# Attention scores of a macaron block: three score banks in strict turn, loops written out, and the scores for the maxima issued first

## The diff under test

The scores of bank number n, counted through all sequences (`bank_of`), use PSUM bank n % 3 of their kind, in place of the two tables; each product waits until the one three banks earlier has been taken. As 40 banks a sequence is not a multiple of three, the loops over pairs of sequences on TensorE, ScalarE and GpSimd are written out (6 sequences each). At each place TensorE waits for the bank of the maxima and issues its first product before it waits for the transposed one's bank; the second products follow in the order transposed, maxima (before: maxima, transposed).

```diff
-        S_USES = (0, 1, 2, 0, 1, 2, 0, 1, 2, 1)
-        S_SINCE = [next(d for d in range(1, BANKS) if S_USES[(k - d) % BANKS] == S_USES[k]) for k in range(BANKS)]
-        S_FREE = max(S_SINCE)
-
-        ST_USES = (2, 0, 1, 2, 1, 0, 1, 2, 0, 1)
-        ST_SINCE = [next(d for d in range(1, BANKS) if ST_USES[(k - d) % BANKS] == ST_USES[k]) for k in range(BANKS)]
-        ST_FREE = max(ST_SINCE)
+        FREE = 3
...
+        def bank_of(half, par, t, k):
+
+            return SEQ_BANKS * (2 * half + par) + BANKS * t + k
...
-                    yield nc.tensor.matmul(sm[S_USES[k]][:, col:col + width], qst[par][rows, h, i * P:(i + 1) * P],
+                    yield nc.tensor.matmul(sm[bank_of(half, par, t, k) % FREE][:, col:col + width], qst[par][rows, h, i * P:(i + 1) * P],
                                            kst[par][rows, h, 0:width], start=True, stop=True)
...
             def s_waits(half, par, t, k):
 
                 if k == 0:
                     pe.wait_ge(stacked[par][t], (half + 1) * STACK)
-                n = SEQ_BANKS * (2 * half + par) + BANKS * t + k
-                pe.wait_ge(s_taken, n + 1 + S_FREE - S_SINCE[k])
+                pe.wait_ge(s_taken, bank_of(half, par, t, k) + 1)
 
             def st_waits(half, par, t, k):
 
                 if k == 0:
                     pe.wait_ge(max_in[par][t], (half + 1) * MAX_LOADS)
-                n = SEQ_BANKS * (2 * half + par) + BANKS * t + k
-                pe.wait_ge(st_taken, n + 1 + ST_FREE - ST_SINCE[k])
+                pe.wait_ge(st_taken, bank_of(half, par, t, k) + 1)
...
             def both_banks(here, ahead, k):
 
                 here_products, ahead_products = st_products(*here, k), s_products(*ahead)
+                s_waits(*ahead)
+                s_last = next(ahead_products)
                 st_waits(*here, k)
                 st_last = next(here_products)
-                s_waits(*ahead)
-                s_last = next(ahead_products)
+                st_more = next(here_products, None)
                 s_more = next(ahead_products, None)
-                st_more = next(here_products, None)
+                (st_more or st_last).then_inc(st_psum, 1)
                 (s_more or s_last).then_inc(s_psum, 1)
-                (st_more or st_last).then_inc(st_psum, 1)
 
...
-            with pe.Fori(0, B // 2 - 1) as i:
+            for i in range(B // 2 - 1):
                 for n in range(STEPS, 3 * STEPS):
                     slot(*moved(i, 0, 0, n))
...
-                nc.scalar.activation(prob[t % 2][:, k * T:(k + 1) * T], st[ST_USES[k]][:, :], ACT.Exp,
+                nc.scalar.activation(prob[t % 2][:, k * T:(k + 1) * T], st[bank_of(half, par, t, k) % FREE][:, :], ACT.Exp,
                                      scale=SCALE).then_inc(st_taken, 1)
...
-            with act.Fori(0, B // 2 - 1) as i:
+            for i in range(B // 2 - 1):
                 for n in range(STEPS, 3 * STEPS):
                     slot(*moved(i, 0, 0, n))
...
-                    scores = sm[S_USES[k]][:, col:col + width]
+                    scores = sm[bank_of(half, par, t, k) % FREE][:, col:col + width]
...
-            with pool.Fori(0, B // 2 - 1) as i:
+            for i in range(B // 2 - 1):
                 window(*moved(i, 1, 0, 0)[:2])
                 window(*moved(i, 1, 0, STEPS)[:2])
```

More of the change, by code:

```diff
@@ L482, in st_products @@
                     h, rows = HG * (t % 2) + 2 * pair + hh, slice(row_tile(t), row_tile(t) + TILE)
-                    yield nc.tensor.matmul(st[ST_USES[k]][:, col:col + width], kst[par][rows, h, j * P:(j + 1) * P],
+                    yield nc.tensor.matmul(st[bank_of(half, par, t, k) % FREE][:, col:col + width], kst[par][rows, h, j * P:(j + 1) * P],
                                            qst[par][rows, h, j * P:T], start=True, stop=True)
@@ L640, in gate_start @@
                 if k == 2:
-                    pe.wait_ge(s_taken, SEQ_BANKS * B + S_FREE)
+                    pe.wait_ge(s_taken, SEQ_BANKS * B + FREE)
                 elif k == 5:
@@ L656, in _ @@
             slot(B // 2, 0, 0)
-            pe.wait_ge(st_taken, SEQ_BANKS * B + ST_FREE)
+            pe.wait_ge(st_taken, SEQ_BANKS * B + FREE)
             pe.wait_ge(max_sb, STEPS * B)
@@ L838, in slot @@
                         beside()
-            act.sem_inc(st_taken, ST_FREE)
+            act.sem_inc(st_taken, FREE)
             act.sem_inc(pv_taken, 1)
@@ L1004, in _ @@
                 dve.sem_inc(ffn[f]["taken"], 2)
-            dve.sem_inc(s_taken, S_FREE)
+            dve.sem_inc(s_taken, FREE)
             dve.sem_inc(qk_taken, 1)
@@ L1219, in split_maxima @@
                 m, rest, parts = row_max[:, t % 2], max_rest[:, t % 2], max_parts[:, t % 2]
-                pool.wait_ge(s_taken, BANKS * step + BANKS + S_FREE)
+                pool.wait_ge(s_taken, BANKS * step + BANKS + FREE)
                 pool.wait_ge(max_psum, step + 1)
@@ L1234, in select @@
                     banks = prob[t % 2][:, 5 * pair * T:(5 * pair + 5) * T]
-                    first = SEQ_BANKS * (2 * half + par) + BANKS * t + 5 * pair + ST_FREE
+                    first = SEQ_BANKS * (2 * half + par) + BANKS * t + 5 * pair + FREE
                     pool.wait_ge(st_taken, first + 2)
```

## The program it belongs to

```python
x = L0_attn_x                                   # 8 x 512 x 128, float32
x = x + 0.5 * ffn(layernorm(x))                 # 8 experts, the best 2 weighted
x = x + attn(layernorm(x))
x = x + 0.5 * ffn(layernorm(x))

def attn(x):
    q, k, v = split(x @ Wqkv.T)                 # 16 heads of 8 channels, rotated
    scores = einsum('bhqd,bhkd->bhqk', q, k) / sqrt(8)
    scores = where(causal, scores, -inf)
    p = softmax(scores)                         # over the keys
    return (p @ v) @ Wo.T
```

## The kernel as it stood

| what | value |
|---|---|
| time, median of 3 runs | 575.41 us (572.1 to 578.57) |
| the profiled execution's own time | 571.39 us |
| its span in the trace | 568.9 us |
| TensorE busy | 532.5 us, 94% |
| VectorE busy | 500.3 us, 88% |
| ScalarE busy | 367.0 us, 65% |
| GpSimd busy | 241.8 us, 43% |

### One profiled run, no edit

One profiled execution on the slowest core, in us unless ns is written; L12 is line 12 of the kernel. 1 busy time (PEld: TensorE's weight loads), 2 busy tenths in 40 slices (PEclk: granted clock), 3 DMA queues, 4 the chain that ended last, 5 costly groups with the idle time before them and its releaser, 6 DMA issues.

```text
span 568.9 us, 15103 instructions
## 1 busy us (share of the span) xinstructions
PE 532.5 (94%) x4191; PEld 332.1 (58%) x4191; DVE 500.3 (88%) x2220; ACT 367.0 (65%) x709; POOL 241.8 (43%) x494
## 2 busy tenths in 40 slices
PE   6999999999999999999989998998989999999996
PEld 3888888888853233333333333333323588888886
DVE  4899999998999999999999998999992388888876
ACT  3665567556532687777787776778778555555552
POOL 1217645764556555445454544545454311111100
PEclk8999999999999899999999998999999999999999
DMA  9600122043261222111221121111000000000001
GB/s 245 145 2 19 38 55 56 9 131 83 57 118 50 58 58 59 56 50 43 59 58 41 46 57 46 40 57 30 2 4 3 1 1 20 20 19 18 19 19 37
DMA packets 24963, 27.46 MB, mean 48 GB/s; under 512 B 6224, under 2 KB 20560, under 8 KB 24784
## 3 DMA queue, kind: packets, MB, share of 16 engines
q1 hardware_dynamic: 22544, 25.78, 17.3%
q10 hardware_dynamic: 2368, 1.12, 0.7%
HBM read 18.10 MB, written 8.39 MB: 47 GB/s over the span
## 4 chain that ended last, share of the span: by engine, by line
PE 62%; DVE 17%; issue 8%; ACT 4%; POOL 3%; ACTq 0%; DVEq 0%; POOLq 0%
PE bank L382 15%; PE bank L546 11%; DVE bank L1065 8%; PE bank L483 7%; PE bank L475 6%; PE bank L364 5%; PE bank L366 4%; PE bank L365 4%; DVE row_max L1065 4%; PE bank L556 3%; PE bank L337 2%; PE bank L566 1%; ACT prob L807 1%; DVE x L975 1%; DVE acc L975 1%
## 5 line engine op out<-in xcount | busy, mean ns | idle before, releaser
L1065 DVE CUSTOM_DVE_ANT_0 bank<-bank,mask 128x512 f32<-128x512 f32 (+3 forms) x512 | 233.9, 523 | 6.4 <-PE bank L475 6.1
L807 ACT ACTIVATE prob<-bank 128x512 f32<-128x512 f32 x320 | 181.4, 603 | 61.8 <-PE bank L483 59.1
L1213 POOL TENSOR_SCALAR_AFFINE_SELECT prob<-prob 128x256 f32<-128x256 f32 x256 | 101.2, 408 | 117.8 <-ACT prob L807 116.2
L475 PE MATMUL bank<-kst,qst 61*128 61x512 bf16 (+3 forms) x512 | 112.1, 305 | 18.7 <-DVE row_max L1065 18.1
L975 DVE SCALAR_TENSOR_TENSOR acc<-bank,weight,acc 128x128 f32<-128x128 f32 x384 | 111.2, 343 | 16.2 <-PE bank L382 13.4
L483 PE MATMUL bank<-qst,kst 64*128 64x512 bf16 (+3 forms) x512 | 106.6, 303 | 2.3 <-ACT prob L807 1.6
L382 PEld LDWEIGHTS bank<-w,hidden 128*128 128x128 f32 x768 | 100.0, 192 | 9.9 <-issue 2.2
L714 ACT ACTIVATE hidden<-bank,b 128x512 f32<-128x512 f32 x96 | 66.3, 690 | 57.5 <-PE bank L366 57.5
L382 PE MATMUL bank<-w,hidden 128*128 128x128 f32 x768 | 102.4, 276 | 0.4 <-DVE acc L975 0.4
L546 PE MATMUL bank<-prob,v_win 128*9 128x512 f32 (+3 forms) x1024 | 93.2, 438 | 2.4 <-ACT xt_a L819 2.4
L483 PEld LDWEIGHTS bank<-qst,kst 64*128 64x128 bf16 x512 | 36.4, 94 | 82.3 <-ACT prob L807 65.2
(11 more groups left out here) (108 smaller groups left out, 715.5 us busy)
## 6 DMA issues: line engine op xcount, KB each, us to landing
qk_parts_dram<-qk_parts SPq DMA_DIRECT2D x48, 128.0 KB, 2.3
qst<-qk_parts_dram SPq DMA_DIRECT2D x64, 64.0 KB
kst<-qk_parts_dram SPq DMA_DIRECT2D x32, 96.0 KB
kst<-qk_parts_dram SPq DMA_DIRECT2D x32, 64.0 KB
qst<-qk_parts_dram SPq DMA_DIRECT2D x64, 32.0 KB
out<-x SPq DMA_DIRECT2D x8, 256.0 KB, 2.3
kst<-qk_parts_dram SPq DMA_DIRECT2D x32, 32.0 KB
x<-in_x SPq DMA_DIRECT2D x2, 256.0 KB, 4.0
```

The costliest lines, as they stand in the source:

```text
L475: yield nc.tensor.matmul(sm[S_USES[k]][:, col:col + width], qst[par][rows, h, i * P:(i + 1) * P], kst[par][rows, h, 0:width], start=True, ...
L807: nc.scalar.activation(prob[t % 2][:, k * T:(k + 1) * T], st[ST_USES[k]][:, :], ACT.Exp, scale=SCALE).then_inc(st_taken, 1)
L1065: last = nc.vector.tensor_tensor_reduce(out=scores, in0=scores, in1=mask[:, T - width:T], scale=1.0, scalar=NEG, op0=ALU.add, op1=ALU.max, ...
L1213: nc.gpsimd.affine_select(out=out, in_=out, compare_op=ALU.is_ge, fill=0.0, base=0, pattern=pattern, channel_multiplier=-1).then_inc(causa ...
```

## A guess before measuring

VectorE was taken to bound the attention, its idle time (some 7 us) capping the gain; bank turns and new order against a small cost summed to minus 2.5 us, 575.4 to 573 us, 8 in 10 between 567 and 579 us.

## Measured

Run time went down by 0.97%.

The changed kernel takes 566.7 us (median of 20 runs, 563.83 to 571.46) against 572.0 us of the kernel before (median of 20 runs; the 575.41 us shown ahead was that of the first three): a ratio of 0.9903, 95% interval 0.9877 to 0.9929. It is about 1% faster, 5.5 us by the ratio. The forecast was 573 us from a start of 575.41 us, a gain of 2.4 us, with a range that began at 567 us.

The account below looks back on a forecast made before the run.

Parts of the forecast that it names:

- The sign: Whole kernel: faster, 575.4 to 573 us; faster by over 1% 0.27, within 1% 0.56, slower by over 1% 0.17.
- the forecast's best case: Whole kernel: minus 5 us at best, from a start of 575.4 us.
- VectorE sets the pace of the attention: Attention, about 200 to 428 us: VectorE busy 174.5 of 180 us, ScalarE 137.4 us; VectorE's instructions stay as they are.
- the waits of TensorE and ScalarE the longest: Attention: TensorE and ScalarE wait longest, on taken or filled banks; VectorE waits for scores in 14 places, 4.8 us.
- The ceiling: Attention: gain no more than VectorE's idle time, 5.5 us in 180 us, some 7 us for the whole attention.
- Minus 2.5 us likely: Whole kernel: only part of VectorE's idle time comes back, from 575.4 to 573 us.
- the term of the banks: Attention score banks: the table reuses some after two places, strict turns always leave three; a gain without its own size.
- those around TensorE's other jobs: Attention, around the value products: VectorE's idle time while TensorE serves neither kind of scores stays; no size given.
- issuing the maxima's scores first helps: Each place on TensorE: feeds VectorE before waiting on ScalarE; 62.4 us of waits stood ahead of the transposed product.
- a small cost: Each place on TensorE: maxima's second product after both transposed ones costs a tenth or two of a microsecond when buffers run dry.
- written-out loops matter on no engine that sets the pace: Loops on TensorE, ScalarE, GpSimd: register arithmetic and three branches dropped on engines with slack; one VectorE stall takes 1.75 us.
- The strongest way to the other side: TensorE idles at maxima's wait, clock falls, 1.75 us at some six places: about 585 us; slower by over 1% 0.17.

## Review

### Why the prediction was wrong

The forecast was 573 us, a gain of 2.4 us, with a range whose lower end, 567 us, lies just above the measured 566.7 us. The sign was right and the size was less than half of the measured 5.5 us, which is also more than the forecast's best case of 5 us. Its start, 575.41 us, was 3.4 us above the median of 20 runs; from 572.0 us the same gain would have meant 569.6 us, still 2.9 us too many. The main cause of the outcome is the strict turns of the maxima's three banks: with the loops written out and the old order kept, turns for the maxima's banks alone brought the time of a sequence in the attention from 32.33 to 31.47 us and the kernel to a ratio of 0.9879 (0.9818 to 0.9941); putting back only the table's longer waits at two of ten places brought them to 32.32 us and 0.9953 (0.9914 to 0.9992).

- That VectorE sets the pace of the attention and that no instruction of it changes: right. It is busy 177.67 of 180 us after the change, and its late starts, 6.9 us of them from 240 to 404 us, became 2.3 us. Not all of the 4.6 us comes back, as a late maximum of 512 columns is itself shorter by 0.03 us from its start to the next accumulator read (0.62 against 0.65 us): the period fell by 0.69 us (32.34 to 31.65), which is 3.4 us over the five sequences of that stretch. The forecast called the waits of TensorE and ScalarE the longest; one of GpSimd on ScalarE, 110.0 us, is longer still, and nothing hangs on it here.
- The ceiling, "no more than VectorE's idle time": wrong as a ceiling. Over six sequences the attention got shorter by 6.3 us, where VectorE had been idle for 6.2 us, and 2.4 us of idle time are still there. Back to back, a maximum starts 0.08 to 0.09 us before the one ahead of it is done, in the same instant as that one's accumulator read, which takes 0.14 us. A late maximum loses this overlap first, and only what goes beyond the accumulator read shows as idle time: a start 0.43 us late shows 0.29 us. With the loops written out and the tables kept, the view of the waits shows 2.5 us in 10 waits (240 to 400 us), where the start times show 59 late starts with 7.0 us (240 to 404 us).
- "Minus 2.5 us likely", that is under half of the idle time: this is the step that failed, the term of the banks being mis-sized. The forecast named that the table gives a bank out again after two places, but put no price on it, and it took the rest of the gaps for those around TensorE's other jobs, which would stay. The two belong together: with the two-place waits, the scores for one maximum of 128 columns come half-way through the maximum ahead of it, behind four transposes of TensorE, and with turns before that maximum has begun. With turns and the old order VectorE starts late 7 times in 164 us, with the two-place waits put back 58 times. The turns are worth 0.84 us a sequence with the old order and 5.0 us over six sequences (194.20 to 189.17), and of these 5.0 us only 2.0 us had been idle time of VectorE (4.22 to 2.19 us), while 3.0 us had counted as busy (189.98 to 186.98 us). The Trainium skill (Perfetto Trace Analysis, § Optimization Strategy) says that the same gap, repeating on the engine that should be saturated, can mean too few buffers. The trace agrees as to the gap, 0.29 us ahead of the same maximum in sequence after sequence, but the number of banks was three before and after; what closed it was the distance between two uses.
- That issuing the maxima's scores first helps: wrong. Alone it made the kernel slower, ratio 1.0075 (1.0041 to 1.0108), and put back to the old order the changed kernel is no slower, 0.9896 against 0.9903. The forecast counted the 62.4 us that TensorE waited for ScalarE ahead of the transposed product as time to win. Moving them bought VectorE nothing: with the new order alone its late starts grew from 6.9 to 9.0 us. The forecast did name a small cost, the maxima's second product behind both transposed ones; measured is a cost of the whole order, 0.16 us a sequence with turns and 0.37 us with the tables. That it is this second product and not the first wait was not tried apart.
- That written-out loops matter on no engine that sets the pace, beyond the one stall: nearly right. Alone they took 2.4 us off six sequences, 1.9 us of it in the one with the stall and 0.5 us in the other one with a turn of the loop; the ratio, 0.9981 (0.9947 to 1.0016), can't be told from 1.
- The strongest way to the other side, TensorE stands idle and its granted clock falls, as in the stretch with the stall: it didn't come. From 240 to 420 us the clock is 1.00 in the changed kernel. The forecast also read the stall the wrong way round. In the kernel before, the clock fell to 0.50 at 346.7 us and stayed there for 3.4 us, eight value products took 1.90 us in place of 1.05 us, and VectorE ran dry only then, for 1.68 us. What made the clock fall stays open.
- Sum over six sequences: loops 2.4 us and turns 5.0 us to the good, new order 1.1 us to the bad, together 6.3 us. The ratio is worth 5.5 us. A part may be given back before the steady stretch: in each of the three kernels in which the maxima's banks take strict turns, without the table's longer waits, TensorE waits once for the DMA that brings the first maxima, 2.0 to 2.5 us between 166 and 212 us, and in the others 0.3 to 1.0 us. How much of that reaches the end was not measured by itself.

### What to carry to other kernels

Where the engine that sets the pace is fed through a ring of buffers, look at the distance between two uses of the same buffer at every place, not at the number of buffers: three banks by a table that twice in ten places reuses one after two places cost 0.86 us of 32.33 us a sequence against three banks in strict turn. Measure how late the pacing engine starts by the start times of its own instructions, since the waits showed well under half of it here, where instructions overlap (2.5 us against 7.0 us). When an engine seems to stall, look at the granted clock and at how long its running instructions take before blaming the program around it. And take a change of several parts apart before keeping it all: here one of three parts costs time, and the kernel without it has the shorter period (31.49 against 31.65 us).

### What was not expected of the hardware

Two maxima of VectorE that follow each other overlap by 0.08 to 0.09 us, and the second one starts in the same instant as the accumulator read of the first (both at 263.91 us in the kernel with turns and the old order). A maximum of 512 columns is recorded with 0.73 us when it follows so and with 0.70 us when it starts late, which is no gain: from one accumulator read to the next it is 0.65 us when on time (263.26 to 263.91) and 0.72 us when late (263.68 to 264.40). In the kernel before, TensorE's granted clock fell to 0.50 for 3.4 us in the middle of the steady attention, at 346.7 us. Its matmuls had been busy for 2.00, 1.58 and 1.57 us of the three stretches of 2 us before 346 us, no less than in such stretches at about the same place with the loops written out (1.54 to 2.00 us from 338 to 348 us), where the clock stayed at 1.00. The kernel that keeps the loops and has the new order shows the same fall, also just behind the start of the loop's third pass. The start of the second pass brought no fall, and its period was 0.5 us longer all the same.
